# A branch taken ahead of the last stores: SyncE's way over a general path, in an attention and mixture kernel

### What is the reference?

```python
x = x + attention(group_norm(x))       # 16 images of 96 x 32 x 32, 8 heads of 12, softmax over 1024 positions
x = x + mixture(group_norm(x))         # 4 experts, the 2 best for each position

# of the mixture:
top_v, top_i = top_k(softmax(x_flat @ gate_w + gate_b), 2)
top_w = softmax(top_v)
present = (top_i[:, :, None] == arange(4)[None, None, :]).any(0)   # over ALL positions of ALL images
coef = einsum('ke,kbhw->ebhw', present, wmap)                      # wmap is top_w, laid out by image
out = einsum('ebohw,ebhw->bohw', y, coef)                          # y: the experts' two layers
```

### What was edited?

SyncE stores the first image as before. Then it waits for the verdict, reads it, and branches; the three stores of the second image stand behind the branch (and once inside the general path, ahead of it, on a semaphore of their own). The count of the choices moves on TensorE ahead of the third mixing product and the second spread, and on VectorE the count and the verdict come ahead of the first half's last two operations. The semaphores `res_ready` are now not among those that the general path clears.

```diff
+COUNT = SLOTS + 6.5
...
-    put(SLOTS + 8, "count")
+    put(COUNT, "count")
...
-        stored = fixed("stored")
+        stored, stored_last = fixed("stored"), fixed("stored_last")
...
-        res_ready = [sem(f"res_ready{b}") for b in range(OWN)]
+        res_ready = [fixed(f"res_ready{b}") for b in range(OWN)]
...
-            results = [(b, i, slice(i * HALF, (i + 1) * HALF)) for b in range(OWN) for i in range(HALVES)]
-            results[-1:] = [(OWN - 1, HALVES - 1 + i, slice(N - HALF + cols.start, N - HALF + cols.stop))
-                            for i, cols in enumerate(LAST_SHARES)]
-            for b, i, cols in results:
+            def store(b, i, cols, done):
+
                 sp.wait_ge(res_ready[b], i + 1)
-                sp.dma_start(out[b, :, cols], res[:, b, cols]).then_inc(stored, 16)
+                sp.dma_start(out[b, :, cols], res[:, b, cols]).then_inc(done, 16)
+
+            def store_last(done):
+
+                store(OWN - 1, 0, slice(0, HALF), done)
+                for i, cols in enumerate(LAST_SHARES):
+                    store(OWN - 1, 1 + i, slice(N - HALF + cols.start, N - HALF + cols.stop), done)
+
+            for i in range(HALVES):
+                store(0, i, slice(i * HALF, (i + 1) * HALF), stored)
             sp.wait_ge(flags_ready, 1)
             done = sp.value_load(complete[0:1, 0:1], min_val=0, max_val=1)
-            sp.wait_ge(stored, 16 * len(results))
-
-
             with sp.If(done == 0):
+                store_last(stored)
+                sp.wait_ge(stored, 16 * (HALVES + 1 + len(LAST_SHARES)))
                 sp.dma_start(queue, x_rest).then_inc(queued, 16)
...
                 sp.wait_ge(stored_again, 16 * OWN)
+            store_last(stored_last)
+            sp.wait_ge(stored, 16 * HALVES)
+            sp.wait_ge(stored_last, 16 * (1 + len(LAST_SHARES)))
...
-                    for blk in range(BLK):
+                    for blk, slot in enumerate((SLOTS + 6, COUNT, SLOTS + 7)):
                         mix(BLK * HALVES + blk)
-                        if blk < HALVES:
-                            do_jobs(SLOTS + 6 + blk)
-                    do_jobs(SLOTS + 8)
+                        do_jobs(slot)
...
-                if mixing:
-                    finish(1, 0)
-                do_jobs(SLOTS + 8)
+                do_jobs(COUNT)
                 if mixing:
                     step(nc.vector.tensor_copy(flags[:], raised[:]))
                     step(nc.vector.tensor_reduce(least[:], flags[:], AX.X, ALU.min))
                     nc.vector.tensor_copy(complete[:], least[:]).then_inc(flags_ready, 1)
+                    finish(1, 0)
                     for i, cols in enumerate(LAST_SHARES):
                         finish(1, 1, cols, i)
```

### Where does the old version spend its time?

One profiled execution on the slowest core, in us unless ns is written; L12 is line 12 of the kernel. 1 busy time (PEld: TensorE's weight loads), 2 busy tenths in 40 slices (PEclk: granted clock), 3 DMA queues, 4 the chain that ended last, 5 costly groups with the idle time before them and its releaser, 6 DMA issues.

```text
span 268.2 us, 3789 instructions; the slowest of 8 cores (264.7 to 268.2 us)
## 1 busy us (share of the span) xinstructions
PE 250.6 (93%) x1306; PEld 87.1 (32%) x1308; DVE 191.9 (72%) x407; ACT 166.4 (62%) x334; POOL 50.7 (19%) x66
## 2 busy tenths in 40 slices
PE   5999659999999999999999999999999999999990
PEld 1244313323333232333223223322234232256450
DVE  2448646888877988979898897989895352637760
ACT  2289422867766787667768766776778767702610
POOL 6063029904900200300020030002002100002100
PEclk9999957999999999999999999999999999999998
DMA  6325555400482151100000010000001000000111
GB/s 158 72 32 93 126 155 143 126 9 2 143 227 73 28 188 55 45 2 2 0 2 5 0 42 1 2 0 3 6 0 42 4 0 0 0 2 0 59 31 40
DMA packets 8794, 12.87 MB, mean 48 GB/s; under 512 B 3696, under 2 KB 5712, under 8 KB 8408
## 3 DMA queue, kind: packets, MB, share of 16 engines
q1 hardware_dynamic: 8336, 12.43, 17.6%
q10 hardware_dynamic: 432, 0.12, 0.3%
HBM read 8.72 MB, written 3.00 MB: 44 GB/s over the span
## 4 chain that ended last, share of the span: by engine, by line
PE 84%; SPq 4%; DMA 4%; issue 2%; DVE 1%; ACT 1%; ACTq 0%; DVEq 0%
PE ps L811 23%; PE ps L769 22%; PE ps L787 19%; PE ps L725 4%; SPq L385 2%; DMA Ks<-k_first_scratch 2%; DMA place<-in_ident 2%; PE ps L875 2%; PE ps L691 2%; PE ps L644 2%; PE ps L586 2%; PE ps L702 1%; PE ps L658 1%; PE ps L684 1%; SPq L403 1%
## 5 line engine op out<-in xcount | busy, mean ns | idle before, releaser
L1340 DVE TENSOR_REDUCE hm<-ps 128x1 f32<-128x512 f32 x224 | 139.5, 682 | 28.2 <-PE ps L787 28.1
L1057 ACT ACTIVATE probs<-ps 128x512 f32<-128x512 f32 x256 | 132.7, 600 | 40.2 <-PE ps L769 40.1
L769 PE MATMUL ps<-Qs,Ks 111*128 111x512 bf16 x256 | 93.8, 381 | 0.4 <-ACT probs L1057 0.4
L787 PE MATMUL ps<-Ks,Qs 108*128 108x512 bf16 x224 | 86.2, 389 | 5.8 <-issue 5.5
L811 PE MATMUL ps<-probs,V 128*32 128x512 f32 x512 | 68.2, 605 | 0.0
L769 PEld LDWEIGHTS ps<-Qs,Ks 111*128 111x128 bf16 x256 | 24.4, 98 | 67.7 <-ACT probs L1057 44.8
L1458 POOL TENSOR_TENSOR mparts<-mts,ones 16x128 bf16<-16x128 f32 x16 | 6.3, 392 | 147.3 <-ACT mts L966 146.7
L787 PEld LDWEIGHTS ps<-Ks,Qs 108*128 108x128 bf16 x224 | 21.9, 98 | 35.5 <-DVE hm L1340 15.9
L811 PEld LDWEIGHTS ps<-probs,V 128*32 128x32 f32 x512 | 10.1, 108 | 24.2 <-ACT probs L1057 23.0
L1190 DVE CUSTOM_DVE_ANT_0 probs<-ps,probs 128x512 f32<-128x512 f32 x16 | 10.2, 688 | 3.8 <-ACT probs L1012 2.3
L616 PE MATMUL ps<-Qs 32*128 32x512 f32 x32 | 11.5, 634 | 0.0
(11 more groups left out here) (127 smaller groups left out, 183.2 us busy)
## 6 DMA issues: line engine op xcount, KB each, us to landing
Qs<-q_scratch SPq DMA_DIRECT2D x18, 144.0 KB
Ks<-k_scratch SPq DMA_DIRECT2D x6, 288.0 KB
Ks<-k_first_scratch SPq DMA_DIRECT2D x4, 288.0 KB
Qs<-q_first_scratch SPq DMA_DIRECT2D x6, 144.0 KB
q_scratch<-parts_all SPq DMA_DIRECT2D x3, 288.0 KB, 7.4
X<-in_x SPq DMA_DIRECT2D x4, 192.0 KB, 4.3
den<-r_scratch SPq DMA_DIRECT2D x3, 256.0 KB
Ks<-parts_all SPq DMA_DIRECT2D x8, 72.0 KB
```

The lines of the kernel that those rows point to most:

```text
L769: mm = pe.matmul(ps[:, bank, n * queries:(n + 1) * queries], Ks[0:ROWS, b, g, j, kt * P:(kt + 1) * P], Qs[0:ROWS, b, half, g, j, tile * P: ...
L787: pe.matmul(ps[:, MXB + m % ROT, :], Qs[0:PAIRS, b, half, g, h, qt * P:(qt + 1) * P], Ks[0:PAIRS, b, g, h, kh * HALF:(kh + 1) * HALF], sta ...
L1057: nc.scalar.activation(probs[:, a % 2, j, :], ps[:, SCORE_BANKS[HG * a + j], :], ACT.Exp, scale=SCALE).then_inc(exp_done, 1)
L1340: nc.vector.tensor_reduce(hm[u % 2][:, h, qt, kh:kh + 1], ps[:, MXB + n % ROT, :], AX.X, ALU.max).then_inc(max_done, 1)
```

### How fast was the old version?

| | |
|---|---|
| median of 3 runs | 269.85 us (269.58 to 271.08) |
| the profiled execution | 270.05 us |
| its span on the slowest core | 268.2 us (all cores: 264.7 to 268.2) |
| PE busy | 250.6 us (93%) |
| DVE busy | 191.9 us (72%) |
| ACT busy | 166.4 us (62%) |
| granted clock, cores | 0.961 to 0.977 of full speed |

### What did the forecast say?

SyncE's branch after the last store was taken to bound the kernel's end. Moving the end from 267.9 to VectorE's 265.6 gives 2.3 us, counted as 2.2 for later-landing stores: 269.85 - 2.2 = 267.65 us, between 266.9 and 269.0.

### Did it help?

New time over old: 0.990, so faster.

The changed kernel took 267.73 us (median of 10 runs, 266.87 to 269.34); the kernel before, run beside it, 271.12 us (10 runs, 269.58 to 271.75). The ratio is 0.990, with a 95% interval of 0.9874 to 0.9925: faster, by about 2.7 us (2.0 to 3.4). The profiled execution took 267.31 us, its cores 263.7 to 265.5 us.

The account below looks back on a forecast made before the run.

Parts of the forecast that it names:

- The main cause: Kernel end: SyncE branches only after the last store lands, draining 2.9 us later at 267.9; the change removes that branch.
- Both halves are needed: Second image's end: verdict at about 257.0 instead of 259.95 to 260.1, so SyncE is back from its branch at about 261.
- What closes the kernel afterwards: Kernel end: SyncE's drain moves to about 265.2, so VectorE's at 265.6 closes the kernel, 2.3 us below 267.9.
- The size: Whole kernel: 2.3 us gained at the end, counted as 2.2 because three stores leaving together may land later.
- The step that failed: Before the last products: TensorE's work sums to the same, so the last store still leaves at 261.9 us.
- The strongest way to the other side: SyncE's branch: code arrives slowly, back at about 266, stores land 3.5 us later, about 271.5 us; slower had chance 0.05.

Follow-up runs that it names:

- second comparison: The changed kernel once more, no edit, against the kernel before, beside three partial versions of the change: 269.65 us, ratio 0.9932 (0.9899 to 0.9965).

### Why was the prediction right, and where its sum was not?

**The main cause: right.** The prediction said that SyncE closes the kernel, because it branches over the general path only when the last store has landed, and that the change takes this branch out of the chain. That is what happened, and it is the main cause of the gain. Before, SyncE's drain came 2.5 to 2.9 us behind its branch on every core, as the last of all engines; from the last VectorE operation to a core's end it took 5.74 us on the mean of the eight cores, and with the change 4.14. (The means are of one profiled execution each.) With SyncE's general path cut to one instruction, and the rest as before, the drain came 0.2 us behind the branch, the end fell to 3.91 us, and the time by 0.5% (ratio 0.9949, 0.9926 to 0.9971).

**Both halves are needed: right.** The prediction let SyncE return at about 261 us, 0.9 us ahead of the last VectorE operation, because the verdict comes early; with the change it returned 1.3 us ahead of it on the slowest core. With SyncE's branch moved and the verdict left late, the first store left 2.7 us behind that operation on the slowest core, and the time was as before (1.002, 0.9988 to 1.0051). With the verdict early and the branch left behind the stores it was not clearly below either (0.998, 0.9952 to 1.0008).

**What closes the kernel afterwards: nearly right.** VectorE's own branch was to be the new end, 2.3 us below SyncE's old one, less 0.1 for three stores that leave together. In the trace of the slowest core VectorE and SyncE come within 0.4 us of each other (264.9 and 265.3 us), with a last store that takes 3.7 us to land and not 3.1; on four of the eight cores SyncE is still the last, on four VectorE.

**The size: the prediction's gain of 2.2 us was too high for this mechanism.** It was read from one core, whose 6.3 us from the last VectorE operation to the end was the longest of eight (5.2 to 6.3). Over all cores the end became shorter by 5.74 - 4.14 = 1.6 us on the mean, some 0.6%.

**The step that failed** is that the last store leaves as before because TensorE's work ahead of the last products is the same. On a core like the one that it was read from this holds; on others it does not. The work is the same, its clock is not. In the old order TensorE does a spread (8 small matmuls), a mixing product, a second spread, a product, the count; behind the second spread the granted clock fell to 0.50 (1.2 GHz, the lower of its two levels) on 11 of 32 cores in four profiled executions, and the stretch from the end of the attention (the reciprocal of the softmax sums) to the last VectorE operation took 26.9 us (once 28.6) and not 25.2. With the count and a product between the two spreads it never fell there, on 32 cores in four others, for 0.1 us of its own cost (25.35 us). With SyncE's path cut short in both kernels, so that the ends were alike (3.9 us), the early count took the ratio from 0.9917 (0.9882 to 0.9952) to 0.9872 (0.9836 to 0.9909): about 0.45%, or 1.2 us, of a time that is that of the slowest of eight cores; the two intervals overlap a little. The counts of falls and the equal ends carry the reading more than this difference does.

In the kernel before, a fall costs less than its 1.7 us: on its two cores with the fall the end was 5.2 and 5.3 us long and on the other six 5.6 to 6.3, so that from that reciprocal to the core's end they took only about 1 us more than cores without any fall. By this, 11 falls on 32 cores, less 0.1 us, make some 0.2 us for a mean core (an estimate), and the early count alone, with SyncE's branch left behind the stores, took the mean span of a core from 267.5 to 267.2 us.

So of the measured 2.7 us (2.0 to 3.4; 1.8 in a second comparison, 1.0 to 2.7, with 271.65 us for the kernel before) about 1.6 us are SyncE's way, which the runs show directly. The rest, 1.1 us in the first comparison and 0.2 in the second, is in part TensorE's clock; how much of it is the clock on the slowest core, and how much is scatter, stays open. On a mean core of the second comparison the change took 1.95 us (267.5 to 265.6) and SyncE's path cut alone 1.6 (to 265.9). The forecast time of 267.65 us was met at 267.73 by luck in part: with one term too large and another missing, and beside a kernel before that took 271.12 us in ten runs, not the 269.85 of three.

**The strongest way to the other side** (SyncE's code comes slowly while stores and other branches compete, so that it is back only at 266 us) did not come about: on the eight cores the first store left 2.5 to 2.7 us behind SyncE's branch. Something of it shows when the verdict is left late and the other engines branch at the same time: there the first store left 2.5 to 3.6 us behind the branch.

### What carries over to other kernels?

A branch over much code is work: look at what each engine does between its last wait and its drain, and let the engine that ends last take its branch while it would wait anyway; that pays only if the value that it tests is there early enough. Read the sum from all cores, not from the slowest alone, which was here also the one with the longest end. When small matmuls and waits are put in another order, look at the granted clock in that stretch on every core, because the slowest core sets the time.

### What did the hardware show that was not expected?

- The price of the same branch instruction goes by where it leads: 0.2 us over one instruction, 2.5 to 2.9 us over SyncE's whole path. TensorE's branch alone is 4.03 us long in the trace of the kernel before; GpSimd, with 66 instructions in that profile where VectorE has 407, branches at 261.2 us and drains at 261.4.
- TensorE's clock fell to half for some microseconds while the busy time of its rows was full (2.00 of 2.00 us; the ends of matmuls are modelled in the trace, so that short pauses need not show in it), behind two groups of eight small matmuls with a product between them. Of 18 falls found in the end of eight profiled executions, 15 began within half a microsecond of the end of such a group of 8 or 16. On one core of the kernel with only the branch moved it stayed at 0.50 for three stretches of 2 us on end. Which part of the order brings it about was not tried.
- Engines that branched 3 us earlier did not make the last store land sooner: from the last VectorE operation to SyncE's branch 2.5 to 3.5 us with only the count and the verdict moved ahead, 2.4 to 3.2 before.
